# Norms summed onto all partitions by a matrix of ones, in the attention of a fused layer on eight cores

### What is the reference?

```python
def attn(x, ...):                      # x is a layernorm of the input; 16 heads of 128
    xc = depthwise_causal_conv(x, conv_w)            # 4 taps per channel
    x_conv = silu(xc + conv_b)
    q, k, v = x @ Wq.T, x @ Wk.T, x @ Wv.T           # reshaped to b, t, H, Dh
    gate = sigmoid(x_conv @ gate_w.T + gate_b)
    q = q / max(norm(q), 1e-12);  k = k / max(norm(k), 1e-12)    # over Dh, per token and head
    S[t] = gamma[h] * S[t - 1] + k[t] * v[t]         # elementwise scan over t
    y = (gate * S * q).reshape(b, t, c) @ Wo.T
    return layernorm(y) * ln_w + ln_b

def ffn(x, ...):                       # hidden size 8192
    hidden = fwht(silu(x @ W1.T) * (x @ W3.T))       # Walsh-Hadamard transform
    return hidden @ W2.T

x = x + attn(layernorm(x));  x = x + ffn(layernorm(x))
```

### What does the change do?

In dup and main, the squares of k (and of q) now go through one bf16 matmul with a 128x128 matrix of ones, which leaves the sum on all 128 partitions; ScalarE takes Ln and Exp of all 128x512 from PSUM into SBUF, and VectorE applies the clamp inside the multiplication (`min(r, 1e12) * kv`). The float32 matmuls that spread the row, the clamp on the row, and the copies of v to SBUF are gone. ScalarE, no longer VectorE, copies k out of PSUM. The projections rotate over six PSUM banks in place of four, the norms have two of their own, and the norm matmuls are issued after a later projection. The gated product moves from GpSimd to VectorE, the gate's intermediate is float32, and ScalarE's Silu of the convolution is done in four portions during dup (after heads 5, 9, 13 and 15) in place of all behind it. The two constants for gamma come by one small load ahead of the large ones. The feed-forward and W2 are not touched. The diff, cut to its core (lines of the kernel before that were taken out of the main stage, VectorE and ScalarE are left out too, they stand above):

```diff
-        Vsum = c3_sb[:, 1:2]
-        V0 = c3_sb[:, 1:3]
-        V1 = c3_sb[:, 0:2]
+        ones1 = ones_row[:, :]
+        Vsum = ones128[:, 0:1]
+        rk = [kb.bitcast(F32)[:, 0:SUB], vb.bitcast(F32)[:, 0:SUB]]
+        rq = [rfac[:, 0:SUB], rfac[:, SUB:2 * SUB]]
+        gt = [rfac[:, 2 * SUB:3 * SUB], rfac[:, 3 * SUB:4 * SUB]]
         cpA = qb.bitcast(F32)[:, 0:SUB]
         cpB = gb.bitcast(F32)[:, 0:SUB]
...
 
 
+        def bank(n):
+            return n % 6
+
+        def main_bank(h, k):
+            return bank(4 * NCH + 8 * h + k)
+
+
+        SILU_AFTER = {5: range(0, 4), 9: range(4, 8), 13: range(8, 12), 15: range(12, 16)}
...
+            E.wait_ge(S["ldt"], 32)
             E.wait_ge(S["vconst"], 1)
-            E.wait_ge(S["ldc"], 128)
-            E.matmul(pb[4][:, 0:NCH], onesf1[:, :], gtmp[:, :], start=True, stop=True).then_inc(S["pgam"], 1)
+            E.matmul(pb[4][:, 0:NCH], rfac[0:1, 0:128], rfac[0:1, 128:128 + NCH],
+                     start=True, stop=True).then_inc(S["pgam"], 1)
...
+                    if i >= 3:
+                        E.wait_ge(S["dkc"], i - 2)
+                    group(bank(2 * i), wslot(jk), lambda c: blk(slotA, c, s)).then_inc(S["dk"], 1)
+                    wait_w(E, jv)
+                    if i >= 3:
+                        E.wait_ge(S["dkv"], i - 2)
+                    group(bank(2 * i + 1), wslot(jv), lambda c: blk(slotA, c, s)).then_inc(S["dv"], 1)
+                    E.wait_ge(S["dksq"], i + 1)
                     if i >= 2:
-                        E.wait_ge(S["dkc"], i - 1)
-                        E.wait_ge(S["dsq"], i - 1)
-                    group(s, wslot(jk), lambda c: blk(slotA, c, s)).then_inc(S["dk"], 1)
-                    wait_w(E, jv)
-                    if i >= 2:
-                        E.wait_ge(S["dvc"], i - 1)
-                    group(2 + s, wslot(jv), lambda c: blk(slotA, c, s)).then_inc(S["dv"], 1)
-                    E.wait_ge(S["dsq"], i + 1)
-                    if i:
-                        E.wait_ge(S["drmax"], i)
-                    E.matmul(pb[4][0:1, :], Vsum, sq[0][:, :], start=True, stop=True,
-                             skip_group_check=True).then_inc(S["dnrm"], 1)
-                    E.wait_ge(S["drr"], i + 1)
-                    if i:
-                        E.wait_ge(S["df2"], i)
-                    E.matmul(pb[5][:, :], ones1, r32(rr[0][0:1, :]), start=True, stop=True).then_inc(S["dbc"], 1)
-
+                        E.wait_ge(S["dln"], i - 1)
+                    E.matmul(pb[6 + i % 2][:, :], ones128[:, :], sq[i % 2][:, :],
+                             start=True, stop=True).then_inc(S["dnrm"], 1)
...
+            def norm(which, s):
+                src = (sq if which == "q" else sk)[s]
+                return E.matmul(pb[6 + s][:, :], ones128[:, :], src[:, :], start=True, stop=True)
...
                 for s in range(NSUB):
                     if h:
...
+                        E.wait_ge(S["mkc"], 2 * (h - 1) + s + 1)
+                    else:
+                        E.wait_ge(S["dkv" if s else "dkc"], 2 * NCH - 2)
+                    group(main_bank(h, s), wslot(jq), lambda c: lnx(c, s)).then_inc(S["mq"], 1)
+                wait_w(E, jk)
+                for s in range(NSUB):
                     if h:
...
+                        E.wait_ge(S["mkv"], 2 * (h - 1) + s + 1)
+                    else:
+                        E.wait_ge(S["dkv" if s else "dkc"], 2 * NCH - 1)
+                    group(main_bank(h, 2 + s), wslot(jk), lambda c: lnx(c, s)).then_inc(S["mk"], 1)
+                    if s == 0:
+                        for s2 in range(NSUB):
+                            E.wait_ge(S["mqsq"], 2 * h + s2 + 1)
+                            if h:
+                                E.wait_ge(S["mlnk"], 2 * (h - 1) + s2 + 1)
+                            else:
+                                E.wait_ge(S["dln"], 2 * NCH)
+                            norm("q", s2).then_inc(S["mnq"], 1)
+                wait_w(E, jv)
                 for s in range(NSUB):
                     if h:
                         E.wait_ge(S["mg1"], 2 * (h - 1) + s + 1)
                     else:
...
+                        E.wait_ge(S["dkv" if s else "dkc"], 2 * NCH)
+                    group(main_bank(h, 4 + s), wslot(jv), lambda c: lnx(c, s)).then_inc(S["mv"], 1)
+                    if s == 0:
+                        for s2 in range(NSUB):
+                            E.wait_ge(S["mksq"], 2 * h + s2 + 1)
+                            E.wait_ge(S["mlnq"], 2 * h + s2 + 1)
+                            norm("k", s2).then_inc(S["mnk"], 1)
+                wait_w(E, jg)
                 for s in range(NSUB):
                     E.wait_ge(S["mqc"], 2 * h + s + 1)
...
                     if h == 0 and s == 0:
                         E.wait_ge(S["csilu"], 2 * NCH)
...
+                    group(main_bank(h, 6 + s), wslot(jg), lambda c: tok(xcv, c, s)).then_inc(S["mg"], 1)
...
                         E.wait_ge(S["matt"], 2 * NCH)
-                        E.wait_ge(S["mvc"], 2 * NCH)
-                        E.wait_ge(S["mg1"], 2 * NCH)
-                        E.wait_ge(S["mf1"], 2 * NCH)
...
 
         def vector(E):
-            E.memset(onesf1[:, :], 1.0).then_inc(S["vconst"], 1)
-            E.memset(onec[:, :], 1.0).then_inc(S["vconst"], 1)
-            E.memset(epsc[:, :], LNEPS).then_inc(S["vconst"], 1)
+            E.memset(cst[:, 2:3], TINY)
+            E.memset(ones128[:, :], 1.0).then_inc(S["vconst"], 1)
+            E.memset(cst[:, 0:1], 1.0).then_inc(S["vconst"], 1)
+            E.memset(cst[:, 1:2], LNEPS).then_inc(S["vconst"], 1)
             E.wait_ge(S["pgam"], 1)
             E.tensor_copy(gbc[:, :], pb[4][:, 0:NCH]).then_inc(S["vconst"], 1)
-            E.wait_ge(S["ldc"], 128)
+            E.wait_ge(S["ldc"], 96)
...
                     i = 2 * h + s
...
+                    E.wait_ge(S["dv"], i + 1)
+                    E.wait_ge(S["dkc"], i + 1)
                     if i >= 2:
...
+                        E.wait_ge(S["dscan"], i - 1)
+                    elif i == 0:
+                        E.wait_ge(S["vnrm"], nv)
+                        E.wait_ge(S["gnrm"], 4 * 2 * NPOOL)
+                    E.tensor_tensor(f[i % 2][:, :], kc[i % 2][:, :], pb[bank(2 * i + 1)][:, :],
+                                    ALU.mult).then_inc(S["dkv"], 1)
                     E.wait_ge(S["dkv"], i + 1)
...
+                    E.wait_ge(S["drk"], i + 1)
+                    E.scalar_tensor_tensor(f[i % 2][:, :], rk[i % 2], INV_EPS, f[i % 2][:, :],
+                                           ALU.min, ALU.mult).then_inc(S["df2"], 1)
+                    E.wait_ge(S["df2"], i + 1)
                     if i:
                         E.wait_ge(S["dscan"], i)
...
+                    if h and s == 0:
+                        E.wait_ge(S["dcar"], h)
+                    E.tensor_tensor_scan(f[2 + s][:, :], gbc[:, h:h + 1].broadcast_to((128, SUB)), f[i % 2][:, :],
+                                         0.0 if s == 0 else f[2][:, SUB - 1:SUB],
+                                         ALU.mult, ALU.add).then_inc(S["dscan"], 1)
+                    if s:
+                        E.wait_ge(S["dscan"], i + 1)
...
                     i = 2 * h + s
...
+                    E.wait_ge(S["mv"], i + 1)
                     E.wait_ge(S["mkc"], i + 1)
...
+                    if i >= 2:
+                        E.wait_ge(S["matt"], i - 1)
+                    elif i == 0:
+                        E.wait_ge(S["dscan"], 2 * NCH)
+                    E.tensor_tensor(f[s][:, :], kc[s][:, :], pb[main_bank(h, 4 + s)][:, :],
+                                    ALU.mult).then_inc(S["mkv"], 1)
                     E.wait_ge(S["mkv"], i + 1)
...
+                    E.wait_ge(S["mrk"], i + 1)
+                    E.scalar_tensor_tensor(f[s][:, :], rk[s], INV_EPS, f[s][:, :],
+                                           ALU.min, ALU.mult).then_inc(S["mf2"], 1)
+                    E.wait_ge(S["mf2"], i + 1)
+                    if i == 0:
+                        E.wait_ge(S["dcar"], NCH)
+                    else:
                         E.wait_ge(S["mscan"], i)
...
+                    E.tensor_tensor_scan(f[2 + s][:, :], gbc[:, h:h + 1].broadcast_to((128, SUB)), f[s][:, :],
+                                         carrym[:, h:h + 1] if s == 0 else f[2][:, SUB - 1:SUB],
                                          ALU.mult, ALU.add).then_inc(S["mscan"], 1)
                     E.wait_ge(S["mscan"], i + 1)
...
+                    E.wait_ge(S["mrq"], i + 1)
+                    E.scalar_tensor_tensor(f[s][:, :], rq[s], INV_EPS, f[2 + s][:, :],
+                                           ALU.min, ALU.mult).then_inc(S["mf1"], 1)
+                for s in range(NSUB):
+                    i = 2 * h + s
+                    E.wait_ge(S["mgate"], i + 1)
+                    E.wait_ge(S["mqc"], i + 1)
```

(169 more changed lines are left out.)

159 lines of the change are left out of this document (14 added, 145 removed).

### Where does the old version spend its time?

The page is one execution under the profiler, slowest core; times in us unless marked ns, Lnnn a source line. Parts: engine busy times, 40 slices in busy tenths (PEclk is TensorE's granted clock), DMA queues, the critical chain, the costliest instruction groups (busy, mean ns, idle before and its releaser), DMA issues.

```text
span 2985.6 us, 29612 instructions; the slowest of 8 cores (2971.2 to 2985.6 us)
## 1 busy us (share of the span) xinstructions
PE 2406.1 (81%) x10322; PEld 1027.9 (34%) x10322; DVE 1121.4 (38%) x1581; ACT 473.7 (16%) x804; POOL 355.2 (12%) x455
## 2 busy tenths in 40 slices
PE   2207777787999999785124999999999999999999
PEld 0002222233334433232002444444444444444444
DVE  1885545552233323103774112412412414633441
ACT  0301111124322323122111111111111111000000
POOL 0340000001211221100312000000000001000000
PEclk9657878779999999998556999999999999999999
DMA  7003221222333333330024444444444446455651
GB/s 170 0 7 50 43 42 30 42 43 50 64 64 64 64 66 55 57 50 8 0 95 89 77 71 71 77 78 71 71 76 79 72 71 102 103 105 112 127 107 46
DMA packets 62673, 199.15 MB, mean 67 GB/s; under 512 B 7232, under 2 KB 11330, under 8 KB 62530
## 3 DMA queue, kind: packets, MB, share of 16 engines
q0 software_dynamic: 47936, 163.60, 32.9%
q1 hardware_dynamic: 14594, 33.66, 3.2%
HBM read 344.03 MB, written 16.78 MB: 121 GB/s over the span
## 4 chain that ended last, share of the span: by engine, by line
PE 74%; DVE 14%; issue 4%; ACT 4%; SPq 1%; DMA 1%; DVEq 0%; ACTq 0%; POOL 0%; POOLq 0%
PE pb L270 54%; PE pb L473 15%; DVE f L527 2%; PE pb L444 1%; DVE xcv L708 1%; DVE f L705 1%; DVE slotA L530 1%; DVE gb L591 1%; DVE qb L594 1%; PE pb L331 1%; DVE R L555 1%; DVE x_sb L690 1%; PE pb L294 1%; DVE lnxb L530 1%; DMA gtmp<-gam 1%
## 5 line engine op out<-in xcount | busy, mean ns | idle before, releaser
L270 PE MATMUL pb<-xcv,wpool 128*128 128x512 bf16 x3264 | 727.2, 380 | 27.3 <-DVE xcv L708 27.3
L270 PEld LDWEIGHTS pb<-xcv,wpool 128*128 128x128 bf16 x3264 | 318.5, 98 | 416.5 <-issue 36.7
L270 PE MATMUL pb<-slotA,wpool 128*128 128x512 bf16 x1536 | 415.9, 437 | 34.8 <-DVE f L527 23.6
L270 PE MATMUL pb<-lnxb,wpool 128*128 128x512 bf16 x1536 | 343.5, 382 | 0.0
L763 DVE TENSOR_TENSOR qb<-sq,pb 128x512 bf16<-128x512 bf16 x128 | 88.0, 687 | 673.3 <-PE pb L270 673.2
L270 PE MATMUL pb<-xcv,wrow 128*128 128x512 bf16 x1344 | 300.5, 379 | 0.0
L270 PEld LDWEIGHTS pb<-slotA,wpool 128*128 128x128 bf16 x1536 | 163.1, 110 | 277.9 <-issue 153.9
L270 PEld LDWEIGHTS pb<-lnxb,wpool 128*128 128x128 bf16 x1536 | 148.4, 98 | 185.3 <-issue 14.0
L934 ACT ACTIVATE sq<-pb 128x512 bf16<-128x512 f32 x128 | 76.4, 597 | 767.2 <-PE pb L270 767.2
L270 PEld LDWEIGHTS pb<-xcv,wrow 128*128 128x128 bf16 x1344 | 131.5, 98 | 158.5
L473 PE MATMUL pb<-x_sb,xcv 128*128 128x512 bf16 x704 | 155.5, 379 | 0.0
(11 more groups left out here) (227 smaller groups left out, 2320.2 us busy)
## 6 DMA issues: line engine op xcount, KB each, us to landing
wpool<-w POOLq DMA_DIRECT2D x100, 512.0 KB, 6.1
wrow<-w POOLq DMA_DIRECT2D x51, 512.0 KB, 6.1
xcv<-w POOLq DMA_DIRECT2D x41, 512.0 KB, 12.3
wpool<-wk POOLq DMA_DIRECT2D x32, 512.0 KB, 6.1
wpool<-wv POOLq DMA_DIRECT2D x32, 512.0 KB, 6.1
x_sb<-x SPq DMA_DIRECT2D x1, 8192.0 KB, 41.5
wpool<-wq POOLq DMA_DIRECT2D x16, 512.0 KB, 6.1
wpool<-wg POOLq DMA_DIRECT2D x16, 512.0 KB, 6.1
```

The costliest lines, as they stand in the source:

```text
L270: mm = E.matmul(pb[bank][:, :], wv[:, c * 128:(c + 1) * 128], rhs(c), start=(c == 0), stop=(c == NCH - 1), skip_group_check=True)
```

### What were the times without the change?

| | |
|---|---|
| median of 3 runs | 2986.67 us |
| profiled execution: its own time | 2987.15 us |
| profiled execution: span of the slowest core | 2985.6 us |
| spans of the 8 cores | 2971.2 to 2985.6 us |
| TensorE (PE) busy | 2406.1 us, 81% |
| VectorE (DVE) busy | 1121.4 us, 38% |
| ScalarE (ACT) busy | 473.7 us, 16% |
| GpSimd (POOL) busy | 355.2 us, 12% |
| chain that ended last | PE 74%, DVE 14%, issue 4%, ACT 4% |

### What did the forecast say?

The prediction took TensorE, running with gaps, to bound dup and main. Savings of 200 in dup, 73 in main, about 11 before it and 7 behind sum to 291 us, giving 2696 us, between 2672 and 2740.

### Faster or slower?

The edit saved 9.3% of the run time.

The changed kernel takes 2714.56 us (median of 4 runs, 2690.43 to 2715.53); the ratio to the kernel before is 0.9073, with a 95% interval of 0.8987 to 0.9158. In three of the four runs two neighbouring cores end some 28 us after the other six; in the one of these runs that was traced they lose it in the first part of W2, at a granted clock of 0.81. All 8 cores of the changed kernel's undisturbed run end between 2680.0 and 2688.9 us.

The account below looks back on a forecast made before the run.

Parts of the forecast that it names:

- the start and everything after 1390 us stay: Outside dup, main and the output projection's first weights: no time gained or lost at the start or after 1390 us.
- The forecast terms: Savings summed to 291 us: dup 200, main's heads 73, gap before main about 11, output projection's first weights 7.
- Dup, forecast 228 us: Dup: 32 half heads of 33 matmuls at 0.216 us, 7.1 us each, without TensorE waiting on the row's chain.
- Silu portions: Dup: each portion holds ScalarE some 7 us and stops TensorE for about 3, so 10 us were added.
- the pace read from the feed-forward: Feed-forward, same weight traffic per matmul, no gaps, clock 1.00: 0.216 us a matmul, applied to dup's half heads.
- the row's chain: Dup: TensorE waits twice in each half head, for squares and inverse root (22.3 and 85.3 us); the change removes this.
- the matmuls' inputs come a projection earlier: Dup: a half head becomes 33 matmuls whose inputs are ready one projection before, so 7.1 us in place of 13.7.
- VectorE ... should stay just under: Dup: VectorE needs 224 us today, sheds evictions of k and v, and should stay just under dup's 228 us.
- Main, forecast 73 us for the heads: Main: a head takes 33.1 us, its 132 matmuls need 28.5, so 16 heads save 73 us.
- 11 for the gap before them: Gap before main, where ScalarE does the Silus: shrinks by about 11 us.
- 7 behind: Output projection: first weights no longer queue behind GpSimd's products, saving 7 of 11 us.
- The strongest other side: ScalarE's Ln, Exp and Silu portions keep TensorE waiting: dup 13.7 us a half head, main 33 a head, about 2990 us.

### What in the prediction was right, and which step failed

The main cause of the measured outcome: in dup, a stage in which TensorE recomputes k and v of earlier tokens, TensorE no longer stands waiting inside the norm's serial chain. Before, on core 0, it waited there 107.6 us in all: 85.3 us for the inverse root, in each of 32 half heads, and 22.3 us for the squares, in 15 of them. It also spent 23 us on float32 spreads of the row, and ran its projections at a mean granted clock of 0.78. After, 5.1 us of waits are left, at a clock of 1.00. Dup went from 436.6 to 234.9 us, 202 of the 303 us that this core gained (the median of its die gained 296, from 2980.2 to 2684.4 us).

- **The step that failed: "the start and everything after 1390 us stay", put at nothing without a reason.** The forecast was 2696 us; measured were 2714.56 us, and 2690.43 us in the one run without a core held back. W2, behind 1390 us and not touched by the change, took 458.5 us in place of 429.8 on two cores of the traced run, at a granted clock of 0.81 in its first part. In three of the four runs two cores ended some 28 us late, and so the median lies 24 us above the undisturbed run. The mechanism forecast for dup and main held all the same; what sets the lower clock off in W2 stays open.
- **The forecast terms held.** They come to 291 us, for dup and main; on core 0 these two stages gave 293.9 us. The undisturbed run is 296 us faster than the kernel before. The start, put at nothing too, gave 7.6 us on core 0. The last of the small constants, behind the load of x, lands at 48.8 us in place of 53.3 there, with two loads fewer in that queue; the other 3 us were not looked into.
- **Dup, forecast 228 us and 10 for Silu portions, that is 200 saved: right, 201.7 saved.** A half head takes 7.12 us, the pace read from the feed-forward. The portions stopped TensorE three times, for 5.1 us in all, half of what was put down. One held ScalarE for 6.3 us, near the 7 put down: a row named ACT_TABLE_LOAD of 1.28 us and 8 Silus in 5.0 us; a second such load of 1.28 us stands ahead of the next Ln.
- **What in the change does it.** The prediction read its rows as two waits in each half head and spoke of "the row's chain" as one thing; the wait for the squares came only in 15 of 32, and has a cause of its own. Two parts were undone alone. With a wait for the inverse root put back behind each norm matmul, 68 us return (pauses of 1.92 us, with the clock at 1.00 behind them). With k's eviction, its copy out of PSUM, put back on VectorE, where it stands behind the convolution, 101 us return (15 waits of 5.0 us, and a slower clock behind each). So the matrix of ones was not enough by itself: half of dup's gain hangs on taking the eviction off VectorE's queue. Nor was it the order on TensorE: the prediction let the matmuls' inputs come a projection earlier, but in dup the norm matmul stood behind v's projection before the change too. What two parts cost when undone one at a time need not add up to what both cost together. With four PSUM banks in place of six the kernel took 2690.26 us: the extra banks did nothing.
- **"VectorE ... should stay just under" TensorE's 228 us: too cautious.** It was busy 165 us in dup. Its load was not the matter before (224 of 438 us) but its order was, by which the eviction of k waited behind 6 us of convolution, and ScalarE's squares and TensorE's norm matmul behind the eviction. In the kernel before, on core 0:

```profile
392.28 0.49 DVE L588 TENSOR_SCALAR qb<-lnxb,cw_sb 128x512 f32<-128x512 bf16 x1
...
397.74 0.75 DVE L597 SCALAR_TENSOR_TENSOR xcv<-lnxb,cw_sb,qb 128x512 bf16<-128x512 bf16 x1
398.41 0.68 DVE L547 CAST kb<-pb 128x512 bf16<-128x512 f32 x1
399.24 0.60 ACT L815 ACTIVATE sq<-pb 128x512 bf16<-128x512 f32 x1 [10.50 <-DVE kb L547]
...
400.12 0.38 PE L326 MATMUL pb<-sq,c_sb 128*1 128x512 bf16 x1 [0.74 <-ACT sq L815]
```

- **The clock.** The prediction took all of the slow matmuls as a loss to be won back. With both pauses of the kernel before filled by matmuls whose result nobody reads it took 2942.67 us (one run) in place of about 2986, so that the lower clock by itself cost it about 43 us. Roughly 76 us of slow matmuls are in the trace (dup's 1024 projection matmuls were busy 297.2 us, against 1024 x 0.216 = 221), so part of them only shortened the wait behind them. With only the pause before the spread filled next to nothing was won (ratio 0.9988), because the faster projections met the other pause. The sum came out right since the change removes both.
- **Main, forecast 73 us for the heads, 11 for the gap before them and 7 behind: right, 92.2 against 91.** A head takes 28.49 us in place of 33.1. With the norm matmuls put back directly behind their projections 39 us return, so a little over half of the heads' gain is the order. Of the other 35 us some 18 are the float32 spreads by the trace of the kernel before: four matmuls a head, 1.12 us, without a wait for them. The rest was not taken apart, and neither the spreads nor the gated product's move to VectorE was undone by itself. Behind main, the wait for the output projection's first weights (11.1 us) gave way to one of 4.0 us for the gated product.
- **The strongest other side did not come.** ScalarE's longer program (98 us of work in 230 us of dup) held TensorE in dup only for the three Silu waits.

### What carries over to other kernels?

When TensorE waits, follow the awaited value through each engine's program order, not its load: here an eviction behind an unrelated convolution on an engine that was half idle cost 101 us, and moving it to another engine removed that. Put a reduction's matmul one group later than its input, so that the other engines' answer comes while TensorE has work (39 us in main); a broadcast sum by a matrix of ones saves the second trip, whose wait alone was worth 68 us in dup. Before counting slow matmuls as a gain, ask what waits behind them: if it is another engine's chain, a faster TensorE only waits longer.

### What did the runs show of the hardware?

With a wait put back in dup of the changed kernel, pauses of 1.92 us once in every 9.2 us left the granted clock at 1.00, the upper level (2.4 GHz), and the matmuls 0.216 us apart. Three longer pauses in the same run, of 3.19 us each, did not end alike: 32 matmuls behind them took 8.75, 7.07 and 9.90 us (31 of them recorded for the first two). With one pause of the kernel before filled, 12 matmuls behind a pause of 3.34 us ran 0.44 us apart at a clock of 0.50, the lower level (1.2 GHz). With k's eviction back on VectorE, the first 5 us behind three pauses of 4.96 us had mean clocks of 0.68 to 0.73, and 32 matmuls took 8.2 to 8.5 us in place of 7.1. So the 1.92 us pauses cost their own length alone, which was not expected, and the length of a pause by itself did not settle what the longer ones cost.

In W2 of the changed kernel, cores 6 and 7 fell to a clock of 0.81 while TensorE was busy without a pause, and came back by themselves. Windows of core 6 (stretch, length; busy time of PE, PEld, DVE, ACT and POOL; clock, DMA share, GB/s):

```profile
2300.00:2350.00 50.00, 50.00 (x192) 20.78 (x191) 20.76 (x19) 0.00 (x0) 4.25 (x8) 0.81 0.56 100
...
2450.00:2500.00 50.00, 50.00 (x233) 22.68 (x232) 20.77 (x19) 0.00 (x0) 4.25 (x8) 1.00 0.56 110
```

192 matmuls in 50 us against 233. 0.81 is neither of the two levels. The Trainium skill, "TensorE: Matmul & The Clock Gate", Part 1, tells of a peak-current limiter that takes a whole die to 13/16 of the clock once three of its cores run dense matmuls, for as long as the load lasts. The level agrees (13/16 is 0.81), the rest does not: all 8 cores ran the feed-forward without a pause for 904 us at 1.00, and here two cores of one die were held back for part of W2 while from 2300 us on the die's other two stayed at 1.00. With k's eviction back on VectorE it was all four cores of a die that ran at 0.81 (2380 to 2480 us, in W2), and they too came back to 1.00 with the matmuls going on. What sets it off stays open; no run was made for it.
